# A unit of matmuls laid to each head's first step, output tiles normalised later, the last tiles split

**Profile.** How to read it: one execution, slowest core, us unless ns; L and a number is a source line. 1 busy time by engine, 2 the same in 40 slices (tenths; PEclk the granted TensorE clock), 3 DMA queues, 4 the chain that set the end, 5 groups by cost and what they waited for, 6 DMA issues and landing times.

```text
span 3436.1 us, 62209 instructions; the slowest of 8 cores (3412.8 to 3436.1 us)
## 1 busy us (share of the span) xinstructions
PE 2642.9 (77%) x14137; PEld 1276.7 (37%) x14400; DVE 1780.9 (52%) x2000; ACT 1777.8 (52%) x3679; POOL 889.2 (26%) x638
## 2 busy tenths in 40 slices
PE   4667577886888878888888788888877777787875
PEld 2334343333344444443444434344443323333332
DVE  4122244565555545655655455555444666666722
ACT  1223222554555556655565566666655445555574
POOL 0333356284212223132122331321321111000001
PEclk8988899999999999999999999999999899998897
DMA  7755433222222223222222232123212121111112
GB/s 139 135 107 123 112 95 111 77 72 39 57 60 55 56 62 90 61 36 54 59 54 64 52 82 58 38 57 65 55 41 56 65 71 65 56 55 53 39 53 82
DMA packets 101691, 237.31 MB, mean 69 GB/s; under 512 B 13668, under 2 KB 63748, under 8 KB 95364
## 3 DMA queue, kind: packets, MB, share of 16 engines
q0 software_dynamic: 18864, 84.42, 15.0%
q1 hardware_dynamic: 82516, 148.90, 13.5%
HBM read 269.44 MB, written 48.38 MB: 92 GB/s over the span
## 4 chain that ended last, share of the span: by engine, by line
PE 58%; DVE 14%; issue 11%; ACT 6%; DMA 4%; POOL 4%; SPq 1%; DVEq 0%; ACTq 0%; another core or an unknown queue 0%; POOLq 0%
PE AUX L467 12%; PE CTX L610 11%; PE S L591 11%; DVE MX L655 9%; PE AUX L544 8%; PE AUX L549 4%; PE AUX L562 3%; ACT P L922 3%; PE AUX L557 3%; PE AUX L568 2%; DVE CXB L714 1%; POOL XN L1049 1%; DMA KP<-ST 1%; DVE XN L785 1%; POOL ACC L1052 1%
## 5 line engine op out<-in xcount | busy, mean ns | idle before, releaser
L655 DVE TENSOR_REDUCE MX<-AUX 128x2 bf16<-128x1024 f32 (+3 forms) x1200 | 1342.1, 1142 | 881.9 <-PE AUX L467 670.7
L922 ACT ACTIVATE P<-S 128x512 bf16<-128x512 f32 (+9 forms) x2560 | 1258.8, 535 | 664.1 <-PE S L591 344.3
L610 PE MATMUL CTX<-P,VP 128*128 128x512 bf16 (+8 forms) x2452 | 870.4, 358 | 330.1 <-ACT P L922 198.3
L467 PE MATMUL AUX<-KP,QP 128*128 128x512 bf16 (+3 forms) x2333 | 707.2, 375 | 299.0 <-DVE MX L655 109.7
L591 PE MATMUL S<-QP,KP 128*128 128x512 bf16 (+3 forms) x2520 | 894.3, 358 | 22.5 <-ACT P L922 9.7
L610 PEld LDWEIGHTS CTX<-P,VP 128*128 128x128 bf16 x2560 | 253.5, 99 | 692.8 <-issue 514.4
L467 PEld LDWEIGHTS AUX<-KP,QP 128*128 128x128 bf16 x2400 | 189.4, 98 | 669.3 <-issue 623.4
L591 PEld LDWEIGHTS S<-QP,KP 128*128 128x128 bf16 x2560 | 252.9, 99 | 284.8 <-issue 67.9
L702 POOL TENSOR_TENSOR ST<-EO,TAB 128x1024 bf16<-128x1024 bf16 x76 | 161.1, 2119 | 607.4 <-ACT EO L882 606.1
L1025 POOL TENSOR_TENSOR XN<-XN,BIASB 128x1024 f32<-128x1024 f32 x34 | 80.0, 2358 | 731.0 <-DMA XN<-x 722.8
L882 ACT ACTIVATE EO<-AUX,BKQ 128x512 bf16<-128x512 f32 (+1 forms) x168 | 104.7, 674 | 254.6 <-PE AUX L544 254.6
(11 more groups left out here) (97 smaller groups left out, 2065.7 us busy)
## 6 DMA issues: line engine op xcount, KB each, us to landing
XT<-xbf_d SPq DMA_DIRECT2D x38, 1024.0 KB, 5.4
FW<-gu POOLq DMA_DIRECT2D x64, 512.0 KB, 5.4
TAB<-tab SPq DMA_DIRECT2D x48, 384.0 KB, 6.0
FW<-dn POOLq DMA_DIRECT2D x32, 512.0 KB, 5.3
XN<-x SPq DMA_DIRECT2D x32, 512.0 KB, 4.5
out<-XN SPq DMA_DIRECT2D x32, 512.0 KB, 2.9
KP<-ST SPq DMA_DIRECT2D x192, 64.0 KB, 2.0
QP<-q_d SPq DMA_DIRECT2D x32, 260.0 KB
```

What stands on the lines that cost most here:

```text
L467: i = e.matmul(aux[:, 512 * hh:512 * hh + cols], qp[:, qbuf(s), h, 128 * qt:128 * (qt + 1)], kp[:, n % NSLOT, h, 0:cols], start=True, stop ...
L610: e.matmul(CTX[:, c0:nq], vp[:, n % NSLOT, kt % 4, VO[h]:VO[h] + 128], P[t % 3][:, c0:nq], start=first, stop=last).then_inc(s_pv, 1)
L655: e.tensor_reduce(mx[:, m, 2 * p:2 * p + 2, qt, c], aux[:, :].rearrange("p (b n) -> p b n", b=2)[:, :, 0:cols], axis=AX.X, op=ALU.max).the ...
L922: e.activation(P[t % 3][:, c0:nq], S2[t % 3][:, c0:nq], AF.Exp, scale=0.125).then_inc(s_exp, 1)
```

**Starting point.**

| what | before |
|---|---|
| median of three runs | 3439.28 us |
| profiled execution: its own time, and its span on the slowest core | 3437.69 us, 3436.1 us |
| TensorE busy | 2642.9 us (77%) |
| VectorE busy | 1780.9 us (52%) |
| ScalarE busy | 1777.8 us (52%) |
| GpSimd busy | 889.2 us (26%) |
| TensorE in 1400 to 1800 us: busy, granted clock | 335.52 of 400 us, 1.00 |
| TensorE in 2600 to 3000 us: busy, granted clock | 298.89 of 400 us, 0.91 |
| TensorE in 3350 to 3437 us: busy, granted clock | 45.14 of 87 us, 0.76 |

**Reference program.**

```python
Q, K, V = x @ Wq + bq, x @ Wk + bk, x @ Wv + bv
Q, K = rope_pair(Q, K)                       # over the whole model width
scores = where(causal, -inf, Q @ K.T)        # per head
ctx = softmax(scores / sqrt(64)) @ V
x = layernorm(x + ctx @ Wo + bo)
...
gate_up = grouped_mm(x[tokens], gate_up_proj) + bias
inter = (clip(up) + 1) * clip(gate) * sigmoid(1.702 * clip(gate))
ffn = sum over two experts of weight * (inter @ down_proj + bias)
x = layernorm(x + ffn)
```

**Modification.**

- In each block, at the first slot of every head, the unit part of many matmuls (not S1 or T) that lies nearest, within half a head, is moved to that slot, ahead of its other units; an S1 of the slot before it is moved behind that.
- The second half of an output tile's path (deviation and scale on ScalarE, offset on VectorE, result, store) follows its matmuls by 4, 6, 8 and 9 slots in place of 1, 2, 3 and 4, except for the tiles of blocks 3 and 35; five row buffers (two are the experts' accumulators) take the place of three.
- The last block's four output tiles are split: a unit P multiplies the first seven of eight parts of the context inside the block, and the eighth is multiplied after the end, from CT in SBUF. The output tiles of the block before it move to an earlier part of the block.
- In the side blocks the last six of a block's projections are ordered K first, then V; the projections 16 and 17 move from block 3 to block 2, and the S1 beside them with them.

```diff
+            length = len(kts)
+            for b in range(0, n, length):
+                where = [i for i in range(n) if any(x.kind not in ("S1", "T") for x, _, _ in at[i])]
+                if lo:
+                    where = [i for i in where if i <= b or b >= int(lo * n)]
+                if not where:
+                    continue
+                i = min(where, key=lambda y: abs(y - b))
+                if abs(i - b) > length // 2:
+                    continue
+                many = [y for y in at[i] if y[0].kind not in ("S1", "T")]
+                y = many[-1] if i < b else many[0]
+                at[i].remove(y)
+                before = [z for z in at[b - 1] if z[0].kind == "S1"] if b > 0 else []
+                if b > 0:
+                    at[b - 1] = [z for z in at[b - 1] if z[0].kind != "S1"]
+                at[b] = [y] + before + at[b]
...
                 pr = [x for n in range(4 * s + 4, 4 * s + 8) for x in self.proj(n)]
-                longs += even(pr + [Unit("B")] if s == 1 else pr, 0, 0.72)
-                short += even(self.s1_side(s + 1), 0.8, 0.95)
+                pr = pr[:-6] + [x for x in pr[-6:] if x.kind == "K"] + [x for x in pr[-6:] if x.kind == "V"]
+                if s < 2:
+                    longs += even(pr + [Unit("B")] if s == 1 else pr, 0, 0.72)
+                    short += even(self.s1_side(s + 1), 0.8, 0.95)
+                else:
+                    longs += even(pr, 0, 0.6) + even(self.proj(16) + self.proj(17), 0.62, 1.0)
+                    short += even(self.s1_side(s + 1), 0.72, 0.95)
             else:
-                for n in range(16, 22):
-                    f = (n - 16) / 6
...
+                for n in range(18, 22):
+                    f = (n - 18) / 4
+                    longs += even(self.proj(n), f, f + 0.25)
+                    short += even(self.s1_chunk(4, 7 - (n - 18)), f, f + 0.25)
+                short += even(self.s1_chunk(4, 3), 0.85, 1.0)
...
-                longs += even([Unit("O", s - 1, qt) for qt in range(4)], 0.2, 1.0)
+                longs += even([Unit("O", s - 1, qt) for qt in range(4)], *((0.2, 1.0) if m < 31 else (0.05, 0.45)))
+            if m == 31:
+
+                longs += even([Unit("P", s, qt) for qt in range(4)], 0.68, 0.98)
...
-        for _ in range(8):
+        for _ in range(6):
             self.slots.append((None, []))
         for qt in range(4):
-            alone([Unit("O", 35, qt)])
-            for _ in range(3):
-                self.slots.append((None, []))
+            self.slots.append((None, [(Unit("O", 35, qt), 0, 1)]))
+            self.slots.append((None, []))
...
+def xi(o):
+
+    return o % 3 if o < 2 else (o - 2) % 5
...
+    XR = [XN[i][:, :] for i in range(3)] + [ACC[:, 1024 * i:1024 * (i + 1)] for i in range(2)]
...
-        elif x.kind == "O":
+        elif x.kind == "O" and x.a == 35:
+            e.wait_ge(s_norm, 4 * 36)
+        elif x.kind in ("O", "P"):
             e.wait_ge(s_cx, 16 * (x.a - 28 + 2))
             e.wait_ge(s_wo, 32)
...
+                elif x.kind == "O" and x.a == 35:
+
+                    if k == 7:
+                        i = e.matmul(aux[:, 512 * half:512 * (half + 1)], CT[(4 * 35 + 3) // 2 % 2][:, 128 * x.b:128 * (x.b + 1)],
+                                     WO[:, k, 512 * half:512 * (half + 1)], start=True, stop=True)
+                elif x.kind == "P":
+                    i = e.matmul(aux[:, 512 * half:512 * (half + 1)],
+                                 HB[:, 512 * k + 128 * x.b:512 * k + 128 * (x.b + 1)],
+                                 WO[:, k, 512 * half:512 * (half + 1)], start=(k == 0), stop=(k == 6))
...
+    def lag_o(x):
+
+        return (1, 2, 3, 4) if x.a in (3, 35) else (4, 6, 8, 9)
...
-            dev_at.setdefault(x.slot + 1, []).append(x)
-            scale_at.setdefault(x.slot + 2, []).append(x)
-            out_at.setdefault(x.slot + 3, []).append(x)
+            dev_at.setdefault(x.slot + lag_o(x)[0], []).append(x)
+            scale_at.setdefault(x.slot + lag_o(x)[1], []).append(x)
+            out_at.setdefault(x.slot + lag_o(x)[2], []).append(x)
...
+    def dve_part(e, x):
+
+        o = od.find[("O", 35, x.b, 0, 0)].i
         e.wait_ge(s_u, x.u + 1)
         e.wait_ge(s_xb, o + 1)
-        e.tensor_tensor(xn[:, :], AUX[x.bank][:, :], xn[:, :], ALU.add).then_inc(s_oh, 1)
...
+        e.tensor_tensor(XR[xi(o)], AUX[x.bank][:, :], XR[xi(o)], ALU.add).then_inc(s_pa, 1)
...
-        return x.slot - 12 if x.i < 5 else max(x.slot - 12, outs[x.i - 3].slot + 5)
+        y = rows_slot(x)
+        return y - 12 if x.i < 7 else max(y - 12, outs[x.i - 5].slot + lag_o(outs[x.i - 5])[3] + 1)
...
+                elif x.b == 0 and x.a < 35:
+                    at(od.begin[x.a + 1] + 6, "cx", x)
                 elif x.b == 0:
-                    at(od.begin[x.a + 1] + 6, "cx", x)
+                    at(od.begin[35] + 64 + 12, "cx", x)
...
+                    n = 8 if s < 35 else 7
+                    e.dma_start(HB[:, 0:512 * n].rearrange("p (k c) -> p k c", k=n),
+                                ctx_d[qchunk(s), 0:n].rearrange("k p c -> p k c")).then_inc(s_cx, 16)
```

More of the change, by code:

```diff
@@ L30 @@
 class Unit:
-    PARTS = {"K": 2, "Q": 2, "Q2": 1, "V": 1, "B": 2, "O": 2, "G": 1, "D": 1, "T": 1, "S1": 1, "M": 1}
+    PARTS = {"K": 2, "Q": 2, "Q2": 1, "V": 1, "B": 2, "O": 2, "P": 2, "G": 1, "D": 1, "T": 1, "S1": 1, "M": 1}
     def __init__(self, kind, a=0, b=0, c=0, d=0):
@@ L138, in build @@
                 pr = [x for n in range(4 * s + 4, 4 * s + 8) for x in self.proj(n)]
-                longs += even(pr + [Unit("B")] if s == 1 else pr, 0, 0.72)
-                short += even(self.s1_side(s + 1), 0.8, 0.95)
-            else:
-                for n in range(16, 22):
-                    f = (n - 16) / 6
-                    longs += even(self.proj(n), f, f + 1 / 6)
-                    if n > 16:
-                        short += even(self.s1_chunk(4, 7 - (n - 17)), f, f + 1 / 6)
+                pr = pr[:-6] + [x for x in pr[-6:] if x.kind == "K"] + [x for x in pr[-6:] if x.kind == "V"]
[5 more added lines that the diff above has]
+                    short += even(self.s1_side(s + 1), 0.72, 0.95)
+            else:
+                for n in range(18, 22):
[3 more added lines that the diff above has]
+                short += even(self.s1_chunk(4, 3), 0.85, 1.0)
             block(s, longs, short, s + 1 if s < 3 else None, s > 0)
@@ L381, in build_program @@
     s_cx = sem("cx_ld")
-    s_xn = [sem(f"xn{i}") for i in range(3)]
-    s_os = [sem(f"os{i}") for i in range(3)]
+    s_xn = [sem(f"xn{i}") for i in range(5)]
+    s_os = [sem(f"os{i}") for i in range(5)]
     s_fw = [sem(f"fw{i}") for i in range(4)]
@@ L394, in build_program @@
     s_zero, s_qz = sem("zero_strips"), sem("zero_rows_q")
+    s_pa = sem("part_added")
     s_oh, s_ln, s_lr = sem("resid"), sem("ln"), sem("ln_scale")
@@ L436, in pe_bank @@
             e.wait_ge(s_oh, y.i + 1)
+        elif y.kind == "P":
+            e.wait_ge(s_pa, y.i + 1)
         elif y.kind == "M":
@@ L537, in pe_unit @@
             for k in range(8):
-                if (8 * half + k) * parts // 16 != part:
+                if (8 * half + k) * parts // 16 != part or (x.kind == "P" and k == 7):
                     continue
@@ L781, in dve_out @@
         o = x.i
-        xn = XN[o % 3]
+        xn = XR[xi(o)]
         e.wait_ge(s_u, x.u + 1)
-        e.wait_ge(s_xb, o + 1)
-        e.tensor_tensor(xn[:, :], AUX[x.bank][:, :], xn[:, :], ALU.add).then_inc(s_oh, 1)
+        if x.a == 35:
+            e.wait_ge(s_pa, x.b + 1)
+        else:
+            e.wait_ge(s_xb, o + 1)
+        e.tensor_tensor(xn, AUX[x.bank][:, :], xn, ALU.add).then_inc(s_oh, 1)
         e.wait_ge(s_oh, o + 1)
@@ L790, in dve_out @@
         dve_rows(e, xn, STAT[:, 20 * (o % 3):20 * (o % 3) + 20], s_ln, 3 * o)
+    def dve_part(e, x):
+        o = od.find[("O", 35, x.b, 0, 0)].i
+        e.wait_ge(s_u, x.u + 1)
+        e.wait_ge(s_xb, o + 1)
+        e.tensor_tensor(XR[xi(o)], AUX[x.bank][:, :], XR[xi(o)], ALU.add).then_inc(s_pa, 1)
     def dve_scale(e, x):
@@ L838, in vector_program @@
                     dve_out(e, x)
+                elif x.kind == "P":
+                    dve_part(e, x)
                 elif x.kind == "B":
@@ L948, in act_out @@
         else:
-            dst = XN[o % 3][:, :]
-        e.activation(dst, XN[o % 3][:, :], AF.Identity, bias=st[:, 15:16], scale=st[:, 14:15]).then_inc(s_on, 1)
+            dst = XR[xi(o)]
+        e.activation(dst, XR[xi(o)], AF.Identity, bias=st[:, 15:16], scale=st[:, 14:15]).then_inc(s_on, 1)
     def scalar_program(e):
@@ L1005, in build_program, with rows_slot @@
     outs = [x for x in od.units if x.kind == "O"]
+    def rows_slot(x):
+        return od.find[("P", 35, x.b, 0, 0)].slot if x.a == 35 else x.slot
     def xn_slot(x):
-        return x.slot - 12 if x.i < 5 else max(x.slot - 12, outs[x.i - 3].slot + 5)
+        y = rows_slot(x)
```

(39 more changed lines are left out.)

**Effect.** The edit saved 3.4% of the run time.

The changed kernel takes 0.9655 of the time before (95% interval 0.959 to 0.9721): 3314.11 and 3323.93 us, against 3435.64 and 3439.28 us (runs in which the chip granted one half or all of it a lower clock are left out, here and below). 0.0345 x 3439 is 119 us.

The account below looks back on a forecast made before the run. The prediction took TensorE to set the pace, with only its idle time to win: head boundary 50, output tiles 35 and end 12 sum to 97 us, so 3439 - 97 = 3342 us, range 3290 to 3405.

Parts of the forecast that it names:

- The head boundary: At the heads' ends, laid units would fill TensorE's 122.5 us of waits for VectorE's copy of CTX, winning 50 us.
- The output tiles: Between 2700 and 3350 us, later statistics would win 35 us, from TensorE's 59.3 us of waits for P.
- The end: At the kernel's end, a context reload, a store and a reload (16.4 us) leave the path: 12 us net.
- The side projections: In the side blocks, the reordered projections were counted as nothing.
- The way to the other side: At 72 boundaries that don't wait, laid units delay CTX by 1.74 us each, 125 us: 3467 us; chance 0.06 (over 2% slower).

**Why the prediction was right, and where it was not.**

The measured change is 119 us, 3.45% of the time before. It has no single source. The largest is the later normalisation of the output tiles: with the old short lags put back alone the kernel took 3376 to 3383 us, against 3314 and 3324, which is 58 us. Without the units at the heads' first steps it took 33 us more, with the old order of the side projections 27; and the time after the last head's copy fell from 44.7 to 24.4 us, 20 us, in every kernel that has the split of the last tiles. These add to 138 us. The 20 us leave out what the split costs in the last block (below), and the sizes are loose by some 20 us, since the changed kernel has two runs. The prediction, 97 us, had the direction and three of the four sources, each with its wait. One term was 17 us too large, the others 23, 27 and about 7 us too small.

**The head boundary: right mechanism, over-sized.** CTX is one PSUM bank, and TensorE waited 122.5 us for VectorE to copy it at the heads' ends. The prediction took 50 us of that, by laying a unit of matmuls there; the rule won 33. The wait did fall, to 40.3 us in the whole kernel, and in blocks 5 to 27 from 73.2 us without the rule to 6.6. But those blocks became only 23 us shorter, and 9 of these lie in block 5, in a stall on GpSimd that has no part in the forecast. TensorE's waits for VectorE to empty one of the two AUX accumulators, through which all units go, grew from 99.2 to 159.0 us there; those for an expert unit's bank are 52.6 us of them, from 2.5 in the kernel before. With the row-maximum units moved two steps away from the laid unit these 52.6 us fell to 16.3, but the waits for VectorE's row-maximum reductions rose by 30 us and the whole time was the same (ratio 0.9649 against 0.9655). The statement that the stretch a unit leaves gets shorter by as much, where TensorE is the limit there, was the weak step: behind the wait for the copy stood the waits for the accumulators, and 60 of the 67 us went there.

**The output tiles: right mechanism, under-sized.** The prediction took 35 us, a part of the 59.3 us that TensorE waited for P, ScalarE's probabilities, because ScalarE stood waiting for VectorE's statistics. The short lags put back alone cost 58 us, 56 of them in blocks 28 to 35. The wait of ScalarE for VectorE's statistics is 131.9 us with them and 10.3 without, and TensorE's wait for P 68.8 and 17.7 us. As waits for VectorE's reductions grew by 14 us, TensorE's idle time differs by 30 us, near the forecast. The other 27 us are matmuls that run faster: 2459 of them take 559.9 us at a granted clock of 0.91 and 532.6 us at 0.96. TensorE's clock has two levels, 1.2 and 2.4 GHz, so 0.91 means 18% of the stretch at the lower one and 0.96 means 8%. The prediction began with TensorE's idle time as all that there is to win, and so had no term for the clock, though the page before showed 0.89 to 0.91 in these blocks against 0.97 to 1.00 in the middle of the kernel.

The Trainium skill, "TensorE: Matmul & The Clock Gate", section "HAM oscillation — how this bites in real kernels", says that waits between bursts of matmuls put the clock back to its lower level, so that the next burst starts slow. The trace agrees: with the short lags TensorE stands up to 4.7 us for P, and 23 of its 24 spells at the lower clock begin in a wait of more than 1.5 us or just behind one; with the long lags its longest wait for P is 2.3 us, and the lower clock has 48 us in place of 126. That page's case is a wait for a DMA; here it is a wait for ScalarE, which itself stands in its queue for VectorE, or for VectorE's copy.

**The end: right mechanism, its price open.** The prediction took 16.4 us of a context reload, a store and a reload of rows, with some matmuls, off the end, and counted 12 us net, since seven eighths of the last tiles' matmuls go into block 35. The end became 20 us shorter and block 35 is 1 us longer. That the added matmuls cost so little is owed to the other parts: with the short lags block 35 takes 127.4 us, without the first-step units 119.3, with both 112.1; before it was 110.8. With the short lags, then, block 35 takes back 17 of the 20 us that the end gains. If the parts add up there, the split costs some 24 us in block 35 by itself, where the prediction had at most 12.2; no kernel with the split alone was run.

**The side projections: missed.** The prediction counted the reorder as nothing, with no row for it. With the old order put back the kernel took 3347 to 3349 us, 27 us more. The waits were in the trace before, in the first 729 us: row-maximum matmuls stood for 30.1 us in three waits for rotated keys and 26.4 us in two waits for queries. K ahead of V at a block's end gives the rotation and the load time to finish: blocks 0 and 1, where nothing else was reordered, are 24 us shorter by it. The waits for keys are gone and those for queries 9.6 us, while 21 us came back as waits for the next input chunk.

**The way to the other side.** The prediction named a delay of 1.74 us at each boundary that doesn't wait, 125 us in all, which would reach the probabilities. Its sign didn't appear: in blocks 5 to 27 TensorE waited 70.3 us for P with the rule and 91.3 without (17.7 of these in the one stall in block 5), and the blocks took 1898.6 and 1921.4 us. Single blocks did get longer: block 8 takes 81.0 us with the rule and 76.3 without it; others got shorter, block 10 with 47.2 and 53.5 us.

**What to carry to other kernels.**

A wait that is filled is worth only what the next limit in that stretch leaves: here 67 us of waits at the head boundary were taken away and 60 us came back as waits for VectorE to empty the two accumulators. A stall of an in-order engine off the matmul path, here ScalarE waiting for statistics that VectorE has just begun, can cost twice: once as TensorE's idle time (30 us) and once as a lower granted clock for the matmuls around it (27 us), so read the granted clock of the stretch before pricing it. Look also at the few long waits: three for keys, at most 20.2 us each, were worth a reorder of some units, and a sum of short waits hides them; the same stall can change its name from one trace to the next, as the one in block 5 did (17.7 us for P, 8.6 us for an accumulator).

**What the runs showed of the hardware.**

The same 2459 matmuls took 5% more busy time (559.9 for 532.6 us) when waits of up to 4.7 us stood between them and the granted clock was 0.91 for 0.96, and weight loads 222.0 for 213.9 us, so that TensorE's busy time is no constant of the work even between two kernels with equal numbers of matmuls. The Trainium skill, "Perfetto Trace Analysis", section "Identifying the Most-Contended Engine", warns that matmul busy share is a bad measure of the distance to the limit, since matmuls are pipelined, and names weight-load busy share among the better ones. The trace gives the warning another reason, the clock; and the weight loads' busy time moved with the clock too, by 4%, at the same count.
